# Linear attention from pair sums of squared sines: a stage rewritten around half angle differences

**Trace summary.** The page is one execution under the profiler, slowest core; times in us unless marked ns, Lnnn a source line. Parts: engine busy times, 40 slices in busy tenths (PEclk is TensorE's granted clock), DMA queues, the critical chain, the costliest instruction groups (busy, mean ns, idle before and its releaser), DMA issues. The chain is left out here.

```text
span 3018.8 us, 39933 instructions
## 1 busy us (share of the span) xinstructions
PE 2769.6 (92%) x14368; PEld 1831.2 (61%) x14368; DVE 2143.4 (71%) x2743; ACT 1606.2 (53%) x2203; POOL 1277.8 (42%) x890
## 2 busy tenths in 40 slices
PE   5999999999999999999999997999997854899999
PEld 3455554554554555555555544798886844688888
DVE  6667666666666666667667676985666798896665
ACT  5766766766667666666676664432222210432222
POOL 3433333433433433433433332485553455366554
PEclk9999999999999999999999999999999977999999
DMA  4889789889889889889888885243331001153322
GB/s 120 154 158 168 149 161 164 148 160 162 153 157 162 155 156 163 154 156 163 153 156 162 146 156 111 78 113 77 92 80 61 1 21 35 36 131 77 96 76 80
DMA packets 1099055, 370.13 MB, mean 123 GB/s; under 512 B 1069680, under 2 KB 1081200, under 8 KB 1092848
## 3 DMA queue, kind: packets, MB, share of 16 engines
q1 hardware_dynamic: 1098864, 367.71, 62.3%
HBM read 94.47 MB, written 4.72 MB: 33 GB/s over the span
## 5 line engine op out<-in xcount | busy, mean ns | idle before, releaser
L417 POOL TENSOR_TENSOR a_exponentials_lo<-a_exponentials,a_exponentials_hi 128x1024 f16<-128x1024 f32 x128 | 273.3, 2136 | 1144.6 <-ACT a_exponentials_hi L638 1144.6
L638 ACT ACTIVATE a_exponentials_hi<-a_exponentials 128x2048 f16<-128x2048 f32 x256 | 488.8, 1909 | 9.6 <-ACT a_exponentials L628 2.3
L716 DVE TENSOR_REDUCE a_halfmax<-a_scores_front 128x1 f32<-128x1024 f32 x256 | 312.7, 1221 | 206.9 <-PE a_scores_front L465 189.7
L628 ACT ACTIVATE a_exponentials<-a_scores_front,a_negmax 128x1024 f32<-128x1024 f32 x256 | 284.2, 1110 | 209.2 <-DVE a_negmax L721 209.2
L716 DVE TENSOR_REDUCE a_halfmax<-a_scores_back 128x1 f32<-128x1024 f32 x256 | 313.4, 1224 | 109.5 <-PE a_scores_back L465 101.0
L473 PE MATMUL a_out<-a_turned_hi,a_values_hi 128*128 128x512 f16 x1008 | 383.3, 380 | 0.0
L473 PE MATMUL a_out<-a_turned_hi,a_values_lo 128*128 128x512 f16 x1008 | 382.0, 379 | 0.0
L1054 POOL TENSOR_TENSOR mr_e_inner_lo<-mr_e_inner,mr_e_inner_hi 128x512 fp32r<-128x512 f32 x160 | 219.2, 1370 | 236.8 <-ACT mr_e_inner_hi L1284 236.8
L1114 PE MATMUL mr_banks<-normed_hi,mr_e_w_hi 128*128 128x512 f32 x768 | 303.1, 395 | 1.4 <-ACT mr_weights_by_expert L1273 1.4
L1114 PE MATMUL mr_banks<-normed_lo,mr_e_w_hi 128*128 128x512 f32 x768 | 301.7, 393 | 0.0
L1114 PE MATMUL mr_banks<-normed_hi,mr_e_w_lo 128*128 128x512 f32 x768 | 299.9, 390 | 0.0
(11 more groups left out here) (291 smaller groups left out, 6261.4 us busy)
## 6 DMA issues: line engine op xcount, KB each, us to landing
mr_weights_by_feature<-weights_by_expert SPq DMA_DIRECT2D x30, 768.0 KB, 6.9
mr_e_raw<-in_experts_w SPq DMA_DIRECT2D x48, 384.0 KB, 3.3
mr_weights_by_feature<-weights_by_expert SPq DMA_DIRECT2D x28, 512.0 KB, 7.7
mr_weights_by_feature<-weights_by_expert SPq DMA_DIRECT2D x38, 256.0 KB, 5.2
a_codes<-in_wqkv_codes SPq DMA_DIRECT2D x16, 385.5 KB, 4.4
a_scales<-in_wqkv_scales SPq DMA_DIRECT2D x16, 384.0 KB, 4.4
a_turned_hi<-a_exponentials_hi SPq DMA_TRANSPOSE x256, 4.6
a_turned_lo<-a_exponentials_lo SPq DMA_TRANSPOSE x256, 5.0
```

The lines of the kernel that those rows point to most:

```text
L417: pool.tensor_tensor(El[t][:, 0:HALF], E[t][:, 0:HALF], Eh[t][:, 0:HALF], ALU.subtract)
L628: act.activation(E[t % 2][:, keys], half_of(t, half), ACT.Exp, bias=negmax[:, t:t + 1], scale=SCALE, accum_out=rowsum[qq][:, t, half:half ...
L638: act.activation(Eh[t % 2][:, :], E[t % 2][:, :], ACT.Copy).then_inc(e_hi, 1)
L716: dve.tensor_reduce(halfmax[:, t, half:half + 1], half_of(t, half), AX.X, ALU.max).then_inc(half_ready, 1)
```

**Timings so far.**

| | before |
|---|---|
| median of 3 runs | 3021.16 us |
| the profiled execution | 3020.84 us, span 3018.8 us |
| PE, PEld busy | 2769.6 us (92%), 1831.2 us (61%) |
| DVE busy | 2143.4 us (71%) |
| ACT busy | 1606.2 us (53%) |
| POOL busy | 1277.8 us (42%) |
| mean granted clock | 0.977 |
| the linear stage | 2302 to 2577 us of the span |

**Task.**

```python
q = (x @ Wq.T + bq).reshape(b, s, H, D).transpose(0, 2, 1, 3)      # H 16, D 16
k = (x @ Wk.T + bk).reshape(b, s, HKV, D).transpose(0, 2, 1, 3)    # HKV 8
v = (x @ Wv.T + bv).reshape(b, s, HKV, D).transpose(0, 2, 1, 3)
q = q * cos + _rotate_half(q) * sin                                # rotation by position
k = k * cos + _rotate_half(k) * sin
k = jnp.repeat(k, rep, axis=1); v = jnp.repeat(v, rep, axis=1)

def _softmax_kernel(x, R):
    n = jnp.sqrt(jnp.sum(x * x, axis=-1, keepdims=True))
    p = jnp.einsum('...d,ed->...e', x / jnp.maximum(n, 1e-06), R)  # 8 angles
    return jnp.concatenate([jnp.sin(p), jnp.cos(p)], axis=-1) / math.sqrt(F)
qp, kp = _softmax_kernel(q, rand_matrix), _softmax_kernel(k, rand_matrix)
kv = jnp.einsum('bhsf,bhsd->bsfd', kp, v)      # sums over heads, within a token
out = jnp.einsum('bhsf,bsfd->bhsd', qp, kv)
out = out.reshape(b, s, HID)                   # heads before tokens: rows are mixed
return out @ Wo.T + bo
```

**Change tried.** The linear stage is written anew. The swapped projections are gone: VectorE multiplies the one projection by both tables, and TensorE makes the angles from the two products with two small matrices, the second with its halves swapped. Square norms are taken from the projection ahead of the rotation. Angles are held in turns. GpSimd forms the differences between the query and key angles of all pairs, ScalarE takes the sine of half the difference in place and squares it, and TensorE sums 8 of these for two tiles at once, on top of a constant: the cosine of a difference is one less twice the square of the sine of its half. VectorE reads the sums from PSUM, with the values laid out by feature. The outputs of each block of 512 tokens come back to 32 partitions, are reordered and turned as a block, in place of the normalized rows, and the output projection runs when all four are there. In the core of the diff below the order in which each engine takes its work is shown for TensorE, ScalarE and VectorE. Lines removed are those of the listing above.

```diff
+LF = 2 * LE
+    VT = 2
+    PAIRS = NT // 2
+    DB = 3
+    ROWS = TB // LD
...
+        diff = [sb(f"differences{i}", [P, 2, 2, LE, HT, LKV]) for i in range(DB)]
+        outs = [sb(f"out_products{i}", [P, LH, LD, LKV]) for i in range(2)]
+        one, offset = sb("one", [1, P], BF16), sb("offset", [1, 2 * LH * LKV], BF16)
+        z = tables[0:ROWS, :].rearrange("p (i h d) -> p i h d", i=LD, h=LH)
+        zz = sb("rows", [ROWS, LH, LD, LD])
...
+            def differences(t):
+                n = t // 2
+                if n >= DB:
+                    pool.wait_ge(sums_made, n - DB + 1)
+                keys = angle[:, t, 2, :].rearrange("p (e k) -> p e k", e=LE).unsqueeze(2).broadcast_to([P, LE, HT, LKV])
+                for u in range(2):
+                    queries = angle[:, t, u, :].rearrange("p (e h) -> p e h", e=LE).unsqueeze(3).broadcast_to([P, LE, HT, LKV])
+                    ins = pool.tensor_tensor(diff[n % DB][:, t % 2, u, :, :, :], queries, keys, ALU.subtract)
+                ins.then_inc(diff_ready, 1)
...
+            for b in range(NB):
+                x = S.x[:, of_block(b), :]
+                pool.tensor_tensor(x, x, bo[:, :].unsqueeze(1).broadcast_to([P, TPB, DM]), ALU.add).then_inc(bo_added, 1)
...
-                    pe.matmul(at[:, 0:MID], rot[n % 2][:, t * P:(t + 1) * P], rand[:, :], start=True, stop=True)
+                    at = projected[t // 2][:, (t % 2) * NU + u, :]
+                    cols = slice(t * P, (t + 1) * P)
+                    pe.matmul(at[:, 0:MID], by_cos[n % 2][:, cols], rand[:, 0, :], start=True, stop=False)
+                    pe.matmul(at[:, 0:MID], by_sin[n % 2][:, cols], rand[:, 1, :], start=False, stop=True)
...
+            def add_squares(n):
+                pe.wait_ge(square_ready, 2 * n + 2)
+                if n >= 2:
+                    pe.wait_ge(outs_ready, 2 * n - 2)
+                pe.matmul(of_pair(n), one[:, :], offset[:, :], start=True, stop=False)
+                for e in range(LE):
+                    mm = pe.matmul(of_pair(n).rearrange("p (t u n) -> p t u n", t=2, u=2), S.ident[:, :],
+                                   diff[n % DB][:, :, :, e, :, :].rearrange("p t u h k -> p t u (h k)"),
+                                   start=False, stop=(e == LE - 1))
+                mm.then_inc(sums_made, 1)
+            def turn_rows(b):
+                for c in range(KC):
+                    pe.wait_ge((ordered_first, ordered_second)[c], b + 1)
+                    if b:
+                        pe.wait_ge(z_lo, KC * b - (KC - 1 - c))
+                    for h in range(LH):
+                        mm = pe.transpose(straight[c][:, h * ROWS:(h + 1) * ROWS],
+                                          zz[:, h, c * (LD // KC):(c + 1) * (LD // KC), :].rearrange("p i d -> p (i d)"),
+                                          S.ident[0:ROWS, 0:ROWS])
+                    mm.then_inc(z_turned, 1)
...
+            project(0), project(1), middle(0), project(2), middle(1), middle(2)
+            values(0, 0), project(3), values(0, 1), project(4), middle(3)
+            values(1, 0), project(5), middle(4), middle(5), add_squares(0)
+            project(6), values(1, 1)
+            project(7), values(2, 0), middle(6)
+            project(8), add_squares(1), middle(7)
+            project(9), values(2, 1), middle(8), add_squares(2)
+            project(10), values(3, 0), middle(9)
+            project(11), add_squares(3), middle(10), middle(11), values(3, 1)
+            add_squares(4), add_squares(5)
+            add_squares(6), turn_rows(0)
+            add_squares(7), turn_rows(1)
+            turn_rows(2), turn_rows(3)
             pe.wait_ge(wo_ready, 1)
             pe.wait_ge(v_stored, 2 * NB)
...
+            def squares(*units):
+                for n in units:
+                    act.wait_ge(turned, n + 1)
+                    if n >= 2:
+                        act.wait_ge(mid_made, n - 1)
+                    act.activation(square[n % 2][:, :], straight[n % 2][:, :], ACT.Square,
...
+            def sines(n):
+                for t in range(2):
+                    act.wait_ge(diff_ready, 2 * n + t + 1)
+                    d = diff[n % DB][:, t, :, :, :, :].rearrange("p u e h k -> p (u e h k)")
+                    act.activation(d, d, ACT.Sin, scale=HALF_TURN).then_inc(sine_ready, 1)
+                for t in range(2):
+                    act.wait_ge(sine_ready, 2 * n + t + 1)
+                    d = diff[n % DB][:, t, :, :, :, :].rearrange("p u e h k -> p (u e h k)")
+                    act.activation(d, d, ACT.Square).then_inc(square_ready, 1)
...
+            squares(0, 1, 2), roots(0)
+            squares(3, 4), sines(0), squares(5), roots(1), sines(1)
+            squares(6, 7, 8), sines(2), roots(2)
+            squares(9), sines(3)
+            squares(10, 11), roots(3), sines(4), sines(5)
+            by_head(0, 0), by_head(0, 1), sines(6), rows_hi(0)
+            by_head(1, 0), by_head(1, 1), sines(7), rows_hi(1)
+            by_head(2, 0), by_head(2, 1), rows_hi(2)
+            by_head(3, 0), rows_hi(3)
...
+            VS = -(LH // LKV) * 2.0 / LF
...
                 dve.scalar_tensor_tensor(out=by_cos[i][:, :], in0=straight[i][:, :], scalar=bias[:, u:u + 1],
                                          in1=cos[:, block_of(b)], op0=ALU.add, op1=ALU.mult)
-                dve.scalar_tensor_tensor(out=by_sin[i][:, :], in0=swapped[i][:, :], scalar=bias[:, VT + 1 + u:VT + 2 + u],
+                dve.scalar_tensor_tensor(out=by_sin[i][:, :], in0=straight[i][:, :], scalar=bias[:, u:u + 1],
                                          in1=sin[:, block_of(b)], op0=ALU.add, op1=ALU.mult).then_inc(turned, 1)
...
+            def angles(b):
+                dve.wait_ge(scale_ready, b + 1)
+                for i in range(2):
+                    t = b * TPB + 2 * i
+                    ins = dve.tensor_tensor(
+                        angle[:, t:t + 2, :, :].rearrange("p t u (e h) -> p (t u) e h", e=LE),
+                        projected[i][:, :, 0:MID].rearrange("p x (e h) -> p x e h", e=LE),
+                        heads(root, t).unsqueeze(2).broadcast_to([P, 2 * NU, LE, HT]), ALU.mult)
+                ins.then_inc(mid_used, 1)
+                dve.wait_ge(mid_used, b + 1)
+                flat = lambda x: x.rearrange("p t u n -> p (t u n)")
+                turns = flat(angle[:, of_block(b), :, :])
+                after(dve.tensor_scalar(flat(whole[:, :, :, :]), turns, ROUND, None, ALU.add))
+                dve.scalar_tensor_tensor(out=turns, in0=flat(whole[:, :, :, :]), scalar=ROUND, in1=turns,
+                                         op0=ALU.subtract, op1=ALU.subtract).then_inc(angle_ready, 1)
+            def outputs(t):
+                n = t // 2
+                dve.wait_ge(sums_made, n + 1)
+                s = of_pair(n)[:, t % 2 * LH * LKV:(t % 2 + 1) * LH * LKV].rearrange("p (h k) -> p h k", h=LH)
+                dve.tensor_tensor(outs[t % 2][:, :, :, :], s.unsqueeze(2).broadcast_to([P, LH, LD, LKV]),
+                                  v[:, t, :].rearrange("p (d k) -> p d k", d=LD).unsqueeze(1).broadcast_to(
+                                      [P, LH, LD, LKV]), ALU.mult).then_inc(outs_ready, 1)
+                dve.wait_ge(outs_ready, t + 1)
+                dve.tensor_reduce(o[:, t, :].rearrange("p (h d) -> p h d", d=LD), outs[t % 2][:, :, :, :],
+                                  AX.X, ALU.add).then_inc(o_ready, 1)
...
+            unit(0), unit(1), unit(2), limit_norms(0)
+            store_values(0, 0), unit(3), invert_norms(0), angles(0)
+            store_values(0, 1), unit(4), store_values(1, 0), unit(5)
+            limit_norms(1), invert_norms(1)
+            angles(1), outputs(0), unit(6)
+            outputs(1), store_values(1, 1), unit(7)
+            outputs(2), store_values(2, 0), unit(8)
+            outputs(3), limit_norms(2), unit(9), invert_norms(2)
+            outputs(4), angles(2), store_values(2, 1), unit(10)
+            outputs(5), store_values(3, 0), unit(11)
+            outputs(6), limit_norms(3), invert_norms(3)
+            outputs(7), angles(3), store_values(3, 1)
+            for t in range(8, 12):
                 outputs(t)
-            for t in range(NT):
-                ins = dve.tensor_tensor(S.x[:, t, :], S.x[:, t, :], bo[:, :], ALU.add)
-            dve.wait_ge(back, 16 * NB)
-            order(dve.tensor_copy, LH // 2).then_inc(ordered, 1)
+            rows_lo(0), outputs(12), outputs(13)
+            rows_lo(1), outputs(14), outputs(15)
+            rows_lo(2)
+            order(dve, dve.tensor_copy, NB - 1, 1).then_inc(ordered_second, 1)
+            rows_lo(3)
+            dve.wait_ge(bo_added, NB)
...
+    by_feature = lambda w: w.reshape(LKV, LD, -1).swapaxes(0, 1).reshape(LKV * LD, -1)
```

(144 more changed lines are left out.)

241 lines of the change are left out of this document (90 added, 151 removed).

**Predicted.** VectorE was taken to set the linear stage's pace: 45 + 75 + 30 + 28 = 178 us against 245, so 67 us less, and one or two from the smaller weight split, gave 2953 us, between 2933 and 2980.

**After the run.** Run time went down by 2.3%.

| | before | after |
|---|---|---|
| median of 4 runs | 3021.83 us | 2951.89 us |
| ratio | | 0.9773 (95% interval 0.9752 to 0.9794) |
| profiled execution, its span | 3020.84, 3018.8 us | 2953.07, 2951.2 us |
| first rotation product | 2332.4 | 2329.0 |
| first output product | 2392.7 | 2370.5 |

The stretch from the first rotation product to the last reduction gives 213.8 - 149.9 = 63.9 us of the 67.6 us between the spans. The stages behind are unchanged.

What follows compares the result with a forecast made beforehand.

Steps and rivals of the forecast that it cites:

- VectorE sets the pace before: Linear stage, about 2302 to 2577 us: VectorE leads; output products and reductions take 114.7 of its 153.5 us.
- The output product falls from 4.88 to 2.4 us: Output product of 2048 elements: no strided read, sums from PSUM; with reductions 16 x (2.4 + 2.3) = 75 us against 115.
- The rest of the output phase: Rotation products, norms and angles beside products and reductions: a shorter norm and angle chain leaves about 30 of 39 us.
- Ahead of the first output product 45 us in place of 60: Linear stage before its first output product: swapped projections and the wait for a whole feature block go, 45 us for 60.
- The tail, 28 us in place of 31: Behind the last reduction: bias add and head-by-head turning shrink or start earlier, last block's memory round trip stays; 28 for 31.
- No other engine takes the lead: Linear stage: GpSimd and TensorE lose work, ScalarE gains 4.4 us per two tiles, under VectorE's 9.4; none leads.
- GpSimd loses its rotation sums and half of the pair elements: GpSimd in the linear stage: rotation sums and half the pair elements, 97.8 us before, go.
- The forecast's way to a slower kernel, 3031 us: Linear stage: four engines wait in turns, two tiles stay 19 us, middle matmuls add 10 us in front; slower by over 0.2%: 0.03.
- the start: Ahead of the linear stage: a smaller weight split saves one or two us.

**Why the time fell, and what of the forecast held.**

The main cause of the 69.9 us is that VectorE, which set the pace of most of the linear stage, does 107.9 us of work in place of 192.0 between the first rotation product and the last reduction. From the first output product on, where it was busy 150.5 of 153.5 us, this part now takes 108.4 us, with VectorE busy for 91.3 of them; that is 45.1 us of the gain. Another 18.8 us lie ahead of that product, where TensorE was busy almost throughout; they are explained by runs only in part, as told below. The 84 us of VectorE's work have three parts, the first two priced by runs:

- About 47 us was no work but standing still behind GpSimd. With GpSimd's pair products cut to one feature in sixteen (the other fifteen left out of the sums), in the otherwise unchanged kernel before, VectorE's same 113 instructions took 145.1 us and the kernel 2980.8 in place of 3020.5 us. The change makes GpSimd's share short (32 differences of 1.07 us in place of 16 pair products of 6.14 us) and gives the output product an operand in PSUM, which took 2.28 us whatever GpSimd did.
- About 22 us is the stride. With the values laid out by feature and nothing else changed, the old kernel took 16.2 us less; with them laid out by head in the changed kernel, it took 17.9 us more, and the product 3.64 us in place of 2.28. With the values by head and the sums copied by ScalarE to SBUF as well, the changed kernel took 2979.1 us, 27.2 more, so some 41 us of its gain do not hang on the form of the output product.
- About 17 us is fewer steps of VectorE's in the norm and angle chain: 31.1 us of work without GpSimd's traffic, 14.4 in the changed kernel. Of the difference, 4.6 us are the small steps that refine the inverse norms, which went to GpSimd (5.6 us there, and VectorE waits 3.5 us for them). This is read from two traces; no run took it alone. Some 3 us of row work moved into the stretch against it.

Of these 84 us, 20 came back as idle time: VectorE now stands still for 42.1 us in the stretch, 14.3 of them for the pair sums.

The forecast was 2953 us and the time 2951.9. Its steps:

- VectorE sets the pace before: held for the tiles' outputs, where it was busy 150.5 of 153.5 us; in the 60 us ahead of them TensorE was busy 57.9, VectorE 41.6.
- The output product falls from 4.88 to 2.4 us, 115 us for products and reductions to 75: held, 2.28 and 73.1 us. The 2.4 was put below the row it came from (1.34 ns an element, so 2.74 us) for a fixed part that was not sized. The forecast gave the layout and the PSUM operand as the reasons, and did not see what the second was good for: the product's loss had two halves, 19.2 us of turns with GpSimd and 22.4 of stride. With the values by head and the sums in SBUF the changed kernel's products take 64.0 us, not 78.1, which fits GpSimd's shorter instructions; that was not tried alone.
- The rest of the output phase shrinks from 39 to 30 us: this is the term that was mis-sized. It came to 108.4 - 73.1 = 35.3 us. VectorE's work in it fell from 150.5 - 114.7 = 35.8 to 91.3 - 73.1 = 18.2 us, but 14.3 us of waiting for sums, which the sum had left out, took its place. Taking the sines of two pairs of tiles and one sum earlier cut that wait to 8.6 us, but the kernel took only 2.2 us less, with other waits longer and a granted clock of 0.75 in place of 0.81 in this phase. How much of the wait is the chain through four engines and how much the clock stays open.
- Ahead of the first output product 45 us in place of 60, since the swapped projections and the wait for a whole block go: the size held (41.5), the reason is shown only in part. TensorE's trace has 399 matmuls there before and 239 after. Of the 160, 54 are swapped projections; the others (18 straight projections, 41 for the values, 47 for pair sums) go with the written order, in which six units of rotation stand ahead of the first output product where there were nine, and with the halved pair sums. That was not tried alone. With every projection of the changed kernel made twice the front took 42.5 us, 1 more, but at a granted clock of 0.91 in place of 0.84, so the price of the swapped projections at the same clock is not shown. With GpSimd's traffic cut in the old kernel the front took 52.7 in place of 60.3, so 7.6 us of it hung on VectorE's standing still, with TensorE busy throughout.
- The tail, 28 us in place of 31: 29.5. The last block's reordering waits for its way through memory as before: VectorE stands still 6.7 us for it.
- No other engine takes the lead: missed for the front, where VectorE's waits for TensorE come to 24.0 us. TensorE was busy 39.3 of its 41.5 us, as it had been 57.9 of 60.3 us before, and over the whole stretch it is busy 117.2 us against VectorE's 107.9, partly at the lower of its two clocks (1.2 and 2.4 GHz; mean granted clock 0.82). ScalarE, 63.3 us, and GpSimd, 49.7, do not lead.
- GpSimd loses its rotation sums and half of the pair elements: it did, but the forecast counted this as GpSimd's own relief. It missed the largest part of what VectorE was relieved of, some 47 us of standing still behind those instructions.
- The forecast's way to a slower kernel, 3031 us, had four engines waiting in turns, two tiles still at 19 us, and a front 10 us longer. Two tiles took 108.4 / 8 = 13.6 us and the front grew shorter; the waiting is there, but as the 14.3 us for sums.

That the total came so close is luck, as errors cancelled. Measured against the forecast, the front took 3.5 us less, products and reductions 1.9 less and the start came about 2 us earlier than expected; the rest of the output phase took 5.3 us more and the tail 1.5.

The Trainium skill, SBUF — State Buffer, "Door 1: The DMA port swizzle", states that SBUF is read in lines of 16 bytes and that each access which crosses to a new line pays a penalty, so that four fp32 numbers can be strided for free. The stride here is 16 fp32 numbers, and the traces agree: 3.60 against 2.28 us for 2048 elements.

**What to carry to other kernels.**

Where VectorE leads and GpSimd works beside it, compare the shortest and the mean of each instruction form: a 96-element product with a mean of 2.38 us, beside one of the same size with 0.26, is no work but a long instruction of GpSimd's. Put one operand of VectorE's large products into PSUM and the inner loop of the other in a row, and keep what GpSimd reads from SBUF beside them short. When the leader's work falls below that of its neighbours, count new waiting against the saving: here 20 of 84 us.

**What the runs showed of the hardware that was not expected.**

- The stand-still goes both ways. With the sums in SBUF GpSimd's difference of 1.06 us took up to 4.54 us, about one VectorE product of 3.5 longer, while the medians stayed at 1.07.
- An instruction of one SBUF operand can stand still too: a limit on 96 numbers in place took 3.70 us beside a 4.54 us pair product, and 0.45 on average with GpSimd's products cut.
- With six more projection matmuls for each unit the first output product came only 1 us later, at a mean granted clock of 0.91 in place of 0.84. In the changed kernel itself TensorE had stood still for 2.2 us, and the 5 us from 2350 us on ran at 0.50, the lower level, at which its projections began every 0.43 us and not every 0.23.
